# Bringing a head's turned probabilities back from HBM in one transfer instead of four

## The edit

bring_back issues one transfer of 1 MB for all four quarters of rawT in place of one of 256 KB for each quarter. It waits until all four low parts of the head before are done; each of the four waited for its own quarter's. The four semaphores p_loaded[j] become one, on which each cut waits. The bytes, their places and the pieces that are contiguous (2 KB) are the same.

```diff
-        p_loaded = [sem(f"p_loaded{j}") for j in range(TT)]
+        p_loaded = sem("p_loaded")
...
             def bring_back(n):
 
                 sp.wait_ge(p_stored[n % 2], 16 * TT * (n // 2 + 1))
-                for j in range(TT):
-                    if n:
-                        sp.wait_ge(c_lo, TT * (n - 1) + j + 1)
-                    sp.dma_start(rawT[:, j, :], p_mid[n % SLOTS_D, TT * j:TT * j + TT].rearrange("s k q e -> (s k) (q e)")) \
-                        .then_inc(p_loaded[j], 16)
+                if n:
+                    sp.wait_ge(c_lo, TT * n)
+                sp.dma_start(rawT[:, :, :], p_mid[n % SLOTS_D].rearrange("(j s) k q e -> (s k) j (q e)", j=TT)) \
+                    .then_inc(p_loaded, 16)
...
                     j = tile[2]
-                    act.wait_ge(p_loaded[j], 16 * (n + 1))
+                    act.wait_ge(p_loaded, 16 * (n + 1))
                     if n and j == 0:
                         act.wait_ge(m_done, AT[("O", n - 1)] + 1)
                     nc.scalar.copy(probT[:, HI, j, :], rawT[:, j, :]).then_inc(c_hi, 1)
```

## What the kernel has to compute

```python
x1 = _ln(x) * (1.0 + scale1) + shift1
qkv = (x1 @ qkv_w + qkv_b).reshape(Bc, Tc, 3, H, DH)
q, k, v = (qkv[:, :, 0], qkv[:, :, 1], qkv[:, :, 2])
attn = jnp.einsum('bthd,bshd->bhts', q, k) * scale
attn = jax.nn.softmax(attn, axis=-1)
attn_out = jnp.einsum('bhts,bshd->bthd', attn, v).reshape(Bc, Tc, INNER)
attn_out = attn_out @ out_w + out_b
x = x + gate1 * attn_out
x2 = _ln(x) * (1.0 + scale2) + shift2
h = jax.nn.gelu(x2 @ ffn_w1 + ffn_b1, approximate=False)
x = x + gate2 * (h @ ffn_w2 + ffn_b2)
```

## Where the time went without the edit

| what | value |
|---|---|
| median of 3 runs | 1602.66 us (1602.43 to 1602.71) |
| profiled execution's own time | 1602.59 us |
| its span | 1600.8 us |
| busy PE / DVE / ACT / POOL | 94% / 57% / 35% / 48% |
| chain that ended last | PE 74%, DVE 11%, POOL 7%, DMA 3%, ACT 2% |
| granted TensorE clock, mean | 0.978 |
| rawT<-p_mid transfers | 256 of 256 KB |
| p_mid<-prob transfers | 256 of 256 KB |

### Its profile

One profiled execution on the slowest core, in us unless ns is written; L12 is line 12 of the kernel. 1 busy time (PEld: TensorE's weight loads), 2 busy tenths in 40 slices (PEclk: granted clock), 3 DMA queues, 4 the chain that ended last, 5 costly groups with the idle time before them and its releaser, 6 DMA issues.

```text
span 1600.8 us, 17872 instructions
## 1 busy us (share of the span) xinstructions
PE 1511.1 (94%) x6414; PEld 1195.4 (75%) x6414; DVE 905.5 (57%) x1581; ACT 566.2 (35%) x1166; POOL 762.8 (48%) x795
## 2 busy tenths in 40 slices
PE   4797888899999999999999999999987999999998
PEld 2276676788888888878888888887865778888886
DVE  5667767764645646546465464677735644333355
ACT  1034434353533635436354362543732221111110
POOL 2833635476744638647354783753764204222000
PEclk9899999999999999999999999999998999999999
DMA  8435755585846648566384774857566376223233
GB/s 322 150 106 163 210 174 132 153 256 166 234 129 172 171 138 242 152 192 176 108 236 135 214 197 132 228 138 206 165 200 207 110 227 242 97 92 128 106 125 99
DMA packets 218378, 273.32 MB, mean 171 GB/s; under 512 B 12705, under 2 KB 143841, under 8 KB 215209
## 3 DMA queue, kind: packets, MB, share of 16 engines
q1 hardware_dynamic: 218288, 272.17, 57.3%
HBM read 175.60 MB, written 96.53 MB: 170 GB/s over the span
## 4 chain that ended last, share of the span: by engine, by line
PE 74%; DVE 11%; POOL 7%; DMA 3%; ACT 2%; SPq 2%; issue 2%; DVEq 0%; POOLq 0%
PE ps_m L1168 55%; PE ps_s L1168 18%; POOL probT L710 3%; POOL prob L705 2%; DVE neg_max L1047 1%; DVE stats L935 1%; DVE acc L969 1%; DVE raw L883 1%; POOL W L648 1%; DMA raw<-x_mid 1%; DVE raw L966 1%; SPq L409 1%; PE ps_m L1176 1%; DMA rawT<-p_mid 1%; DMA raw<-in_L_cond_ffn_w 1%
## 5 line engine op out<-in xcount | busy, mean ns | idle before, releaser
L710 POOL TENSOR_TENSOR probT<-rawT,probT 128x512 fp32r<-128x512 f32 x256 | 333.8, 1306 | 351.1 <-ACT probT L854 349.9
L1168 PE MATMUL ps_m<-xT,W 128*128 128x512 f32 x1536 | 364.5, 393 | 0.3 <-DVE xT L1004 0.3
L1168 PEld LDWEIGHTS ps_m<-xT,W 128*128 128x128 f32 x1536 | 289.3, 189 | 65.1 <-DVE xT L1004 1.3
L705 POOL TENSOR_SCALAR prob<-prob,row_inv 128x512 f32<-128x512 f32 x256 | 178.5, 698 | 89.9 <-DVE row_inv L1052 89.2
L1057 DVE STREAM_TRANSPOSE prob<-prob 128x512 f32<-128x512 f32 x256 | 179.4, 702 | 71.3 <-POOL prob L705 68.8
L1168 PE MATMUL ps_m<-probT,V 128*128 128x512 f32 x768 | 196.9, 402 | 22.7 <-POOL probT L710 21.8
L847 ACT ACTIVATE prob<-ps_s,neg_max 128x512 f32<-128x512 f32 x256 | 175.1, 690 | 77.6 <-DVE neg_max L1047 77.6
L1168 PE MATMUL ps_s<-QK 128*128 128x512 f32 x768 | 190.5, 398 | 3.2 <-DVE QK L1006 3.2
L1168 PEld LDWEIGHTS ps_m<-probT,V 128*128 128x128 f32 x768 | 145.3, 193 | 63.4 <-POOL probT L710 24.4
L1168 PE MATMUL ps_m<-W,O 128*128 128x512 f32 x768 | 187.1, 401 | 5.4 <-DVE V L1004 5.4
L1168 PE MATMUL ps_m<-W,xT 128*128 128x512 f32 x768 | 182.3, 395 | 1.2 <-POOL W L648 1.2
(11 more groups left out here) (136 smaller groups left out, 1325.3 us busy)
## 6 DMA issues: line engine op xcount, KB each, us to landing
p_mid<-prob SPq DMA_DIRECT2D x256, 256.0 KB, 4.3
rawT<-p_mid SPq DMA_DIRECT2D x256, 256.0 KB, 3.9
xT<-xT_mid SPq DMA_DIRECT2D x96, 512.0 KB, 6.0
xT_mid<-xT SPq DMA_DIRECT2D x8, 2048.0 KB, 7.4
raw<-in_L_cond_qkv_w SPq DMA_DIRECT2D x12, 1024.0 KB, 5.8
raw<-in_L_cond_ffn_w SPq DMA_DIRECT2D x8, 1024.0 KB, 8.5
acc<-in_x SPq DMA_DIRECT2D x4, 1024.0 KB, 8.5
ada_raw<-in_L_cond_ada_w SPq DMA_DIRECT2D x4, 1024.0 KB, 10.9
```

The costliest lines, as they stand in the source:

```text
L705: nc.gpsimd.tensor_scalar(prob_tile(n, t), prob_tile(n, t), row_inv[:, t:t + 1], 1.0, ALU.mult, ALU.mult).then_inc(norm_done, 1)
L710: nc.gpsimd.tensor_tensor(probT[:, LO, j, :], rawT[:, j, :], f(probT[:, HI, j, :]), ALU.subtract).then_inc(c_lo, 1)
L1168: last = mm(out_ap, stationary(a, k), moving(c, k), start=(k == 0 and n == 0), stop=(k == last_k - 1 and n == len(PAIRS) - 1))
```

## Forecast, written ahead of the run

The prediction took TensorE to bound the middle of the kernel before; a closed reload loop would add 93 us over 15 groups and the tail about 11 us, sum 104 us, giving 1707 us (range 1650 to 1755).

## Measured

New time over old: 1.0472, so slower.

| | median us | profiled execution's own time (its span) |
|---|---|---|
| before | 1602.68 (1602.43 to 1606.55) | 1602.59 (1600.8) |
| after | 1679.03 (1677.67 to 1681.54) | 1681.54 (1679.8) |

The ratio of after to before is 1.0472, 95% interval 1.0451 to 1.0494: slower by 76 us. The mean granted TensorE clock went from 0.978 to 0.973 in the two profiled executions; over 334 to 1134 us, where most of the loss arises, it was 1.00 before and 0.99 to 1.00 after, so the clock is not the cause.

What follows compares the result with a forecast made beforehand.

Steps and rivals of the forecast that it cites:

- TensorE bounds the middle: Mid-kernel, between clumps of V and Y products, a head takes 10.93 us of back-to-back TensorE products; probabilities barely keep up.
- The loop of 14.5 us: Last low part, load, casts and low parts, to the next last low part: 14.5 us against 10.93 us on TensorE.
- the 8.5 us: The part of the predicted loop from a head's first cast to its last low part.
- Two of four heads lose: Clump hides the load and the first head after; the other two lose 6.2 us per group, 93 us for 15.
- the slack of 0.92 us: Mid-kernel time from a head's last low part (743.62) to its matmuls (744.54), subtracted once from each group's loss.
- The tail loses 11 us: In the tail, casts wait for the whole transfer, 3 to 4 us for each of three heads, about 11 us.
- The way to no change: Transfer lands hardly later than the cast was due, 2.3 us after the low part; 1602 us; within 0.2%: 3%.
- The issues saved on the queue: Issues saved on the queue by merging the transfers were claimed to be off the path; no size given.

## Looking back

### Why the prediction was right

The prediction was 1707 us (1650 to 1755), slower. The kernel went from 1602.7 to 1679.0 us, slower by 76 us. The main cause: the reload of a head's probabilities became one serial step, which starts only when the last low part of the head before is done and must end before the first cast. That closes a loop of 13.7 to 14.1 us per head where TensorE needs 10.9. It takes both halves. With only the start made late the kernel took 1616.2 us (ratio 1.0056); with only the first cast waiting for all four quarters, 1609.4 us (1.0023); with both, and still four transfers of 256 KB, 1695.6 us (1.0567). With the one transfer of 1 MB kept and a second buffer, so that it no longer waits for the head before, it took 1604.8 us, 0.9994 of the time before; that kernel leaves out a weight's low part to make room for the buffer, with the same number and size of operations.

- **TensorE bounds the middle, and a head's last low part ends 0.92 us before the matmuls that need it.** Held. The head that took 10.94 us between last low parts takes 13.71 us after, and TensorE's matmuls start within 0.1 us of the end of the low part they need.
- **The loop of 14.5 us: 0.2 to issue, 5.8 to land, 8.5 from first cast to last low part.** The mechanism held; the size was 0.4 to 0.8 us too long. The trace shows 5.75 us from issue to first cast in one head and 6.10 us in the next, so the term that was too large is the 8.5 us: it measured 7.9 us (773.48 to 781.37). Before, the first exponential waited for its row maximum and GpSimd stood idle 0.87 us ahead of the first scaling; when the casts come late the maxima are ready, and that idle time is 0.12 us (775.47 to 775.59). The trace of before read 8.7 us for this stretch; the 8.5 us of the sum is a value that no row gives.
- **Two of four heads lose, 6.2 us for a group, 93 us for 15.** The pattern held: the first head after a clump is on time, the next two rounds are the ones of 13.7 and 14.1 us. By them and the slack of 0.92 us the sum is 5.0 us a group, 75 us for 15. The slack was too large: the next product starts 0.85 us behind the last low part, 1.48 us before, so only 0.63 us of it counts, and 13.71 + 14.06 - 2 x 10.93 - 0.63 = 5.3 us is what that group lost (66.26 to 71.55 us). In the trace the low part that comes first behind the last clump moved from 1174.10 to 1248.58, 74.5 us. That 75 us agrees so closely is partly luck, as the groups are not alike: twelve of them, from 332.83 to 1132.50 us of before, lost 66.4 us, 5.5 us each; the last lost 4.5 us, and the first two together only 3.6 us. In the second of these two the heads already took 14.5 and 14.4 us before (13.6 and 13.7 us after), so the closed loop cost it nothing; the prediction took 10.93 us for all. Of the 93 us, 18 us too many came from the overlong loop.
- **The tail loses 11 us, three to four on each of three heads.** Mis-sized: from that low part (1174.10 us before, 1248.58 us after) to the end of the last low part of all it grew by 4.7 us (58.25 to 62.90). The casts of the last three heads start 75.1, 79.8 and 79.4 us later than before, so the second of the three lost 4.7 us and the last nothing. Their casts' waits for rawT, 10.30 and 5.38 us, replace 6.16 and 5.72 us: these heads were already held by their loads before. With the second buffer they still waited 6.00 and 6.53 us, which speaks against the reuse of the buffer as what holds them; what does was not tested.
- **The way to no change, a transfer that lands within the 2.3 us between the last low part and the next cast.** It did not happen: it landed 5.7 us after its issue at the median. The run that delayed the start alone shows how near it is: there the first quarter allowed a cast 2.66 us after the issue, and 11 us were lost, not 76.
- **The issues saved on the queue are off the path.** Held for the kernel before: with the one transfer and a second buffer the time was 0.9994 of before, no gain from the saved issues. Once the loop is closed they lie on it: four issues span 1.76 us, one takes 0.38 us, and the form with four small transfers behind the same waits was slower than the one with a single transfer (1.0567 against 1.0472 of the time before).

The Trainium skill, "DMA: Bandwidth & Descriptors", section "Rules for kernel authors", advises to coalesce small transfers into one large one, and also to issue a DMA early and wait on its semaphore late. Between the two forms with equal waits the runs go the way of the first rule, by about 15 us, of which a slightly lower granted clock can be a part. The second decided this case: the one transfer gave up both the early issue of three quarters and the late wait for them (76 us), and the second buffer gave back the early issue and with it the time before.

### What to carry to other kernels

Before merging transfers, look at what each of them waits for and who waits for it: the merged one starts at the latest of the starts and ends for everybody at the last landing. Where a buffer is reloaded piece by piece behind its reader, the pieces are a pipeline, and either a piecewise start or a piecewise wait hides most of a load; losing both puts the whole latency on the loop. If the transfers are to be merged, give the buffer a double first, and work out the loop from last read to last read against the bounding engine's pace.

### What the runs showed that was not expected

The two halves of the change are far from additive. With only the start made late the kernel lost 0.56%, with only the first cast waiting for all four quarters 0.23%, and with both 5.67%. A late start still overlaps three quarters with the casts, and a full wait still has only the last quarter to fetch; only together do all four quarters lie between two heads.

The same 1 MB load took 5.7 us to land at the median in the changed kernel and 8.0 to 8.4 us (between 300 and 1100 us) with two buffers, in the kernel that is as fast as before. The time to landing alone says nothing of a transfer's cost.

The stores of the probabilities, whose code is unchanged, land in 5.4 us at the median where they took 4.3 us before; in the timeline after, the stores are issued at 769.10, 1.4 us behind the 1 MB load. Nothing shows that this moved the end.
